# One sweep of the context with a running maximum in the cross-attention of layers 0 and 1

### Which function is being tuned?

```python
x = x + xattn(layernorm(x), ctx, Wq, bq, Wk, bk, Wv, bv, Wo, bo)   # x: 128 x 256, ctx: 12544 x 256

def xattn(x1, x2, Wq, bq, Wk, bk, Wv, bv, Wo, bo):                 # 16 heads of 16
    Q = split_heads(x1 @ Wq + bq)
    K = split_heads(x2 @ Wk + bk)
    V = split_heads(x2 @ Wv + bv)
    scores = einsum('bhqd,bhkd->bhqk', Q, K) / sqrt(16)
    attn = softmax(scores, axis=-1)
    ctx = einsum('bhqk,bhkd->bhqd', attn, V)
    return merge_heads(ctx) @ Wo + bo
```

### What was edited?

`narrow_attention` takes the place of `cross_attention` for layers 0 and 1. The first sweep is gone. While the 7 tiles of one chunk are being attended to, the next chunk's keys and values are made, and its approximate scores: 32 pieces of 128x448 (16 heads, two halves of the chunk), spread over the tiles as 5, 6, 6, 6, 5, 4, 0, each reduced by DVE. GpSimd then forms the new running maximum's three bf16 parts, PE turns them into rows, and DVE copies those. The sum of a chunk stays in one PSUM bank, and is added to `acc` in SBUF, which GpSimd first scales by the exponential of the maximum's change. The low part of the values is folded into the columns of the high one, so a tile's sums take 50 matmuls in place of 32. The second half of each tile's `plo` is computed on GpSimd in place of DVE, and so is the copy of the values' second part (as an addition of zeros). Keys, values, approximate scores and the rows of the maximum share a ring of three PSUM banks; `p32`'s two halves are each tied to one engine. In layer 0, DVE reduces the context's absolute maximum, in place of squares and additions on GpSimd, and layer 3 uses that maximum in place of a square root.

The core of the diff:

```diff
-def cross_attention(core, name, heads, groups, wq, wk, wv, wo, bq, bk, bv, bo, scale):
+def narrow_attention(core, name, wq, wk, wv, wo, bq, bk, bv, bo, scale):
+    ACC, RING0, RINGS = 4, 5, 3
+    TOPS = (5, 6, 6, 6, 5, 4, 0)
...
         @block.gpsimd
+            def value_parts(i, st, t):
+                pool.wait_ge(rest_ready, count(i, TPC, at + 1))
+                nc.gpsimd.tensor_tensor(v[:, st % 2, t, :, dh + 1:AW], left,
+                                        zeros.rearrange("p (h w) -> p h w", h=heads), ALU.add).then_inc(v2_ready, 1)
+                pool.wait_ge(v2_ready, count(i, TPC, at + 1))
+                nc.gpsimd.tensor_tensor(v[:, st % 2, t, :, AW:VW], left, v[:, st % 2, t, :, dh + 1:AW],
                                         ALU.subtract).then_inc(v_ready, 1)
+            def prob_rest(i, st, t):
+                pool.wait_ge(phi_ready, count(i, 2 * TPC, 2 * at + 2 + 2))
+                nc.gpsimd.tensor_tensor(plo[:, at % 2, UW:2 * UW], p32[:, 1], phi[:, at % 2, UW:2 * UW],
+                                        ALU.subtract).then_inc(plo_pool, 1)
+            def slots(i, st, more, loads):
+                for t in range(TPC):
+                    if more:
+                        value_parts(i, st + 1, t)
+                    if loads and t in (2, 4):
+                        lower(i, st + 2, t // 2 - 1)
+                    if t == LAST and more:
+                        step_max(i, st + 1)
+                        prob_rest(i, st + 1, 0)
+                    elif st >= 0 and t < LAST:
+                        prob_rest(i, st, t + 1)
+                    if t == 1 and st >= 0:
+                        acc_scale(i, st)
...
         @block.scalar
+            def probs(i, st, t):
+                for u in range(2):
+                    act.wait_ge(st_full, count(i, 2 * TPC, 2 * at + u + 1))
+                    act.wait_ge(plo_pool if u else plo_ready, count(i, TPC, at + 1))
+                    nc.scalar.activation(p32[:, u], src, ACT.Exp)
+                    nc.scalar.activation(phi[:, at % 2, u * UW:(u + 1) * UW], src, ACT.Exp).then_inc(phi_ready, 1)
...
         @block.vector
+            def top(i, st, t, n):
+                dve.wait_ge(top_in_psum, count(i, PMAX, PMAX * st + n + 1))
+                nc.vector.tensor_reduce(maxima[:, st % 2, h, blk:blk + 1], ps[:, RING0 + at % RINGS, 0:BLK], AX.X,
+                                        ALU.max).then_inc(ring_free, 1)
+            def prob_rest(i, st, t):
+                dve.wait_ge(phi_ready, count(i, 2 * TPC, 2 * at + 1 + 2))
+                nc.vector.tensor_tensor(plo[:, at % 2, 0:UW], p32[:, 0], phi[:, at % 2, 0:UW],
+                                        ALU.subtract).then_inc(plo_ready, 1)
+            def slots(i, st, more, more2, loads):
+                for t in range(TPC):
+                    if t < 2 and more:
+                        key_rest(i, st + 1, t + 2)
+                    if more:
+                        value_rest(i, st + 1, t)
+                        for n in tops_of(t):
+                            top(i, st + 1, t, n)
+                    if FIRST and loads and t in (4, 5):
+                        seen(i, st + 2, t - 4).then_inc(ctx_seen, 1)
+                    if t == LAST and more:
+                        for k in range(2):
+                            rows(i, st + 1, k)
+                    ...
+                        prob_rest(i, st, t + 1)
+                    if t == LAST and st >= 0:
+                        gather(i, st)
...
         @block.tensor
+            def top(i, st, t, n):
+                out = free(i, piece(st - 1, "top", t, n))
+                nc.tensor.matmul(out[:, 0:BLK], qh[rows, h // per, m * P:(m + 1) * P],
+                                 khi[rows, st % 2, h // per, blk * BLK:(blk + 1) * BLK],
+                                 start=True, stop=True).then_inc(top_in_psum, 1)
+            def slots(i, st, more, more2):
+                for t in range(TPC):
+                    if t < 2 and more:
+                        key(i, st + 1, t + 2)
+                    if more:
+                        value(i, st + 1, t)
+                    if t == LAST and more:
+                        shift(i, st + 1)
+                    if t == LAST and more2:
+                        key(i, st + 2, 0)
+                    for u in range(2):
+                        for n in groups3[u]:
+                            top(i, st + 1, t, n)
+                        if scored:
+                            scores(i, *nxt, u)
+                    for n in groups3[2]:
+                        top(i, st + 1, t, n)
+                    if st >= 0:
+                        sums(i, st, t)
+            slots(0, -1, True, True)
+            with pe.Fori(0, LOOPS - 1) as i:
+                for st in range(2):
+                    slots(i, st, True, True)
...
 def l0_xattn(core):
-    cross_attention(core, "l0x", 16, 1, *cross_weights(core, 1), 0.25)
+    narrow_attention(core, "l0x", *cross_weights(core, 1), 0.25)
```

More of the change, by code:

```diff
@@ L148, in split, with tops_of, piece, key_piece @@
     return nc.vector.tensor_tensor(out_lo, src, out_hi.bitcast(F32), ALU.subtract)
-def cross_attention(core, name, heads, groups, wq, wk, wv, wo, bq, bk, bv, bo, scale):
+def narrow_attention(core, name, wq, wk, wv, wo, bq, bk, bv, bo, scale):
     nc = core.nc
-    dh = D // heads
+    heads, dh = 16, 16
     per = heads // DT
[L168 to L179, removed]
-    FIRST = name == "l0x"
[L182 to L195, removed]
+    LOOPS = NCH // 2
+    VW = 3 * dh + 1
+    AW = 2 * dh + 1
+    UW = per * P
+    ACC, RING0, RINGS = 4, 5, 3
+    FIRST = name == "l0x"
+    TOPS = (5, 6, 6, 6, 5, 4, 0)
+    PMAX = 2 * heads
+    LAST = TPC - 1
+    def tops_of(t):
+        return range(sum(TOPS[0:t]), sum(TOPS[0:t + 1]))
+    order = []
+    for t in range(TPC):
+        if t < 2:
+            order.append(("key", t, t + 2))
+        order.append(("value", t, t))
+        order += [("top", t, n) for n in tops_of(t)]
+        if t == LAST:
+            order += [("shift", t, 0), ("shift", t, 1), ("key", t, 0), ("key", t, 1)]
+    PER = len(order)
+    def piece(st, kind, t, n):
+        return PER * (st + 1) + order.index((kind, t, n)) + 2
+    def key_piece(st, hb):
+        return piece(st - 2, "key", LAST, hb) if hb < 2 else piece(st - 1, "key", hb - 2, hb)
+    def top_head(n):
+        hf, m = n // per // 2, n % (2 * per)
+        return hf * per + m % 2 * (per // 2) + m // 4, m // 2 % 2
+    def halves(t):
+        ns = list(tops_of(t))
+        return ns[0:2], ns[2:4], ns[4:]
@@ L245, in cross_attention, with count, tile @@
         ctxT = core.dram["ctxT"].rearrange("(k p) n -> p k n", p=P)
         block = s.ctx.enter_context(nc.Block())
+        def count(i, per_step, extra):
+            return i * (2 * per_step) + extra
+        def tile(st, t):
+            return st * TPC + t
         @block.sync
         def _(sp):
[L250 to L256, removed]
+            sp.dma_start(ctxb[:], ctxT[:, :, 0:CH]).then_inc(ctx_in, 16)
@@ L257, in _ @@
             if core.behind_first_chunks is not None:
                 core.behind_first_chunks(sp, core.w)
[L259 to L279, removed]
+            for c in range(1, NCH):
+                sp.wait_ge(lo_ready, DT * c)
+                if FIRST:
+                    sp.wait_ge(ctx_seen, DT * c)
+                sp.dma_start(ctxb[:], ctxT[:, :, c * CH:(c + 1) * CH]).then_inc(ctx_in, 16)
@@ L281, in _ @@
         @block.gpsimd
         def _(pool):
[L283 to L298, removed]
@@ L318, in _ @@
-            for k in range(DT):
[L319 to L335, removed]
-                        third(*to, t)
+            chain = Chain(pool, pool_chain)
@@ L338, in _ @@
+            for k in range(DT):
+                lower(0, 0, k)
+            slots(0, -1, True, True)
+            with pool.Fori(0, LOOPS - 1) as i:
+                for st in range(2):
+                    slots(i, st, True, True)
+            for st in range(2):
+                slots(LOOPS - 1, st, st == 0, False)
         @block.scalar
@@ L394, in _ @@
-            for hb in range(4):
-                key(0, 0, 0, hb, 6 + hb % 2)
-            with act.Fori(0, PAIRS - 1) as i:
-                for b in range(2):
-                    body_a(i, b)
-            i = PAIRS - 1
-            body_a(i, 0)
-            for k in range(DT):
-                upper(i, 3, k, k_in_psum, i * 8 + 8)
-            for h in range(heads):
-                for kind, n in first_pieces(h):
-                    if kind == "key":
-                        key(0, 0, NCH, n, K_BANK)
-                    else:
-                        first(0, 0, 0, n)
@@ new lines, in first, with factor @@
+            def first(i, st, t):
+                at = piece(st - 1, "value", t, t)
+                act.wait_ge(v_in_psum, count(i, TPC, tile(st, t) + 1))
+                nc.scalar.activation(v[:, st % 2, t, :, 0:dh],
```

(199 more changed lines are left out.)

555 lines of the change are left out of this document (134 added, 421 removed).

### What did one profiled run look like?

The page is one execution under the profiler, slowest core; times in us unless marked ns, Lnnn a source line. Parts: engine busy times, 40 slices in busy tenths (PEclk is TensorE's granted clock), DMA queues, the critical chain, the costliest instruction groups (busy, mean ns, idle before and its releaser), DMA issues. The chain is left out here.

```text
span 3384.7 us, 75577 instructions
## 1 busy us (share of the span) xinstructions
PE 2779.7 (82%) x28871; PEld 2068.7 (61%) x28872; DVE 2409.4 (71%) x3743; ACT 1988.6 (59%) x3044; POOL 623.8 (18%) x787
## 2 busy tenths in 40 slices
PE   4777998895677799999477673599999999999995
PEld 2445766663444567676233562387878787878874
DVE  7997777675699777777522676577777777777773
ACT  2224998893222499999300471276767777777772
POOL 4431222220000122222001330311111111111110
PEclk9898999996698899999699885699999999999997
DMA  3110001001111010000386541100000000000002
GB/s 141 52 59 19 33 22 34 22 2 46 65 54 54 23 33 22 33 22 1 142 314 266 169 135 69 33 13 14 13 14 13 14 13 14 13 14 13 2 2 81
DMA packets 40813, 177.49 MB, mean 52 GB/s; under 512 B 3916, under 2 KB 4172, under 8 KB 35160
## 3 DMA queue, kind: packets, MB, share of 16 engines
q1 hardware_dynamic: 38336, 167.31, 13.9%
q0 software_dynamic: 2048, 6.29, 0.6%
q10 hardware_dynamic: 152, 0.07, 0.0%
HBM read 173.51 MB, written 0.16 MB: 51 GB/s over the span
## 5 line engine op out<-in xcount | busy, mean ns | idle before, releaser
L1222 DVE TENSOR_TENSOR l3x_plo<-l3x_p,l3x_phi 128x512 f16<-128x512 f32 x392 | 290.7, 742 | 120.2 <-ACT l3x_phi L1083 115.2
L491 DVE TENSOR_TENSOR l0x_plo<-l0x_p,l0x_phi 128x1024 f16<-128x1024 f32 x196 | 271.4, 1394 | 124.9 <-ACT l0x_phi L374 124.9
L491 DVE TENSOR_TENSOR l1x_plo<-l1x_p,l1x_phi 128x1024 f16<-128x1024 f32 x196 | 271.4, 1394 | 121.4 <-ACT l1x_phi L374 121.4
L1082 ACT ACTIVATE l3x_p<-psum,l3x_unscale 128x512 f32<-128x512 f32 x392 | 269.1, 686 | 42.0 <-PE psum L1377 39.4
L1083 ACT ACTIVATE l3x_phi<-psum,l3x_unscale 128x512 f16<-128x512 f32 x392 | 266.8, 680 | 0.0
L1204 DVE TENSOR_REDUCE l3x_maxima<-psum 128x1 f32<-128x448 f32 x448 | 256.5, 614 | 0.3 <-PE psum L1351 0.2
L1304 PE MATMUL psum<-l3x_wvh,l3x_chi 128*128 128x256 f32 x784 | 245.9, 314 | 3.3 <-DVE l3x_maxima L1204 2.7
L1189 DVE TENSOR_TENSOR l3x_klo<-psum,l3x_khi 128x448 f16<-128x448 f32 x224 | 139.8, 625 | 137.4 <-ACT l3x_khi L1057 136.4
L546 DVE TENSOR_REDUCE l1x_chunk_max<-psum 128x1 f32<-128x896 f32 x224 | 227.7, 1083 | 10.9 <-PE psum L658 8.8
L546 DVE TENSOR_REDUCE l0x_chunk_max<-psum 128x1 f32<-128x896 f32 x224 | 227.4, 1083 | 10.4 <-PE psum L658 10.2
L1057 ACT ACTIVATE l3x_khi<-psum 128x448 f16<-128x448 f32 x224 | 121.6, 543 | 189.4 <-PE psum L1304 189.2
(11 more groups left out here) (824 smaller groups left out, 8669.6 us busy)
## 6 DMA issues: line engine op xcount, KB each, us to landing
l1f_up<-w_up SPq DMA_DIRECT2D x32, 1024.0 KB, 11.6
l0x_ctx<-ctxT SPq DMA_DIRECT2D x28, 896.0 KB, 4.7
l1x_ctx<-ctxT SPq DMA_DIRECT2D x28, 896.0 KB, 4.7
l1f_down<-w_down SPq DMA_DIRECT2D x32, 512.0 KB, 10.8
l2x_ctx<-ctxT SPq DMA_DIRECT2D x28, 448.0 KB, 3.8
l2x_ctx<-ctx SPq DMA_DIRECT2D x28, 448.0 KB, 3.5
l3x_ctx<-ctxT SPq DMA_DIRECT2D x14, 896.0 KB, 4.6
l3f_w<-mlps SPq DMA_DIRECT2D x3, 2180.0 KB, 8.5
```

The lines of the kernel that those rows point to most:

```text
L491: nc.vector.tensor_tensor(plo[:, tile, cols], p32[:, at % 2], phi[:, tile, cols], ALU.subtract).then_inc(plo_ready, 1)
L1082: nc.scalar.activation(shape(p32[:, at % 2]), src, ACT.Exp, scale=unscale[:, g:g + 1])
L1222: nc.vector.tensor_tensor(plo[:, at % 2], p32[:, at % 2], phi[:, at % 2], ALU.subtract).then_inc(plo_ready, 1)
```

### How fast was the old version?

| | |
|---|---|
| time of the launch, median of 3 | 3375.45 us |
| the profiled execution's own time | 3386.51 us |
| its span in the trace | 3384.7 us |
| mean granted clock of TensorE | 0.923 of full speed |
| PE busy (matmul) | 2779.7 us, 82% |
| DVE busy | 2409.4 us, 71% |
| ACT busy | 1988.6 us, 59% |
| POOL busy | 623.8 us, 18% |

### What was predicted before the run?

GpSimd's 4.8 us plus 1.2 us of excluded DVE work, with handoffs, bound a tile at 6.3 us; 617 plus 30 us against 725 saves 75 a layer, with smaller savings about 175 together: 3200 us, range 3075 to 3330.

### Faster or slower?

Change in run time: +1.6%.

The kernel after takes 3434.6 us (median of 4 runs, 3431.91 to 3438.19) against 3377.22 us before (median of 4): ratio 1.0163, 95% interval 1.0132 to 1.0195. It is slower by 57 us, where 3200 us was forecast. The profiled execution's span is 3432.1 us, at a mean granted clock of 0.897 (before 0.923).

A forecast was written before the change was run, and what follows sets the result against it.

The forecast's parts named there:

- The first sweep is removed: Layers 0 and 1: the first sweep, about 250 us a layer with DVE busy 241 of 253 us, goes away.
- DVE needs 4.9 to 5.2 us a tile: Second sweep, each tile: DVE 4.9 us (5.2 in layer 0); GpSimd's 4.8 plus 1.2 excluded is 6.0, with handoffs 6.3.
- PE's sum: PE in each tile: some 4.5 us busy, plus approximate scores at 0.27 us, 1.25 in all, so up to 5.7 us.
- 98 tiles at 6.3 are 617 us: Second sweep of each layer: all 98 tiles take 6.3 us, 617 us in all, against some 475 us before.
- maximum and scaling: GpSimd in each tile: maximum and scaling take 0.45 us of its 4.8 us.
- The fill step is 30 us: Each layer: the fill step of seven tiles without probabilities takes about 30 us, on top of the 617 us.
- 75 us saved a layer: Layers 0 and 1: 650 us against 725 us for the pair of sweeps, so 75 us saved in each.
- The strongest way to the other side: Exclusion between GpSimd and DVE plus in-order waits reach 7.5 us a tile: about 3430 us; any slower outcome had chance 0.09.

### Why was the prediction wrong?

The forecast was 3200 us (3075 to 3330): in each of the two layers a first sweep of 250 us goes, and the 98 tiles of the second go from 4.85 to 6.3 us each. The kernel takes 3434.6 us, 57 us more than before.

The main cause is the turn of the chunk. Once in 7 tiles the new maximum goes from DVE to GpSimd (three bf16 parts), to PE (rows) and back to DVE (copies) before the next chunk's scores may start, and GpSimd's part stands in its program behind the last tile's half of the low part and two value operations. DVE has the maximum at 435.1 us of the trace, GpSimd begins at 440.5, and PE sits idle for 5.52 us and runs its next matmuls at half the clock. With these GpSimd operations put one tile earlier, and nothing else changed, the kernel took 3301.2 us: 133 us less, and faster than before by 2.3% (ratio 0.9772, interval 0.9726 to 0.9817). That order alone turns a gain of 2.3% into a loss of 1.6%.

Point by point:

- "The first sweep is removed": right. The first exponential of layer 0 starts at 71.8 us, where it was at about 304.
- "DVE needs 4.9 to 5.2 us a tile, PE up to 5.7, GpSimd 4.8, and GpSimd excludes the low part on DVE, so 6.3 us": right in mechanism, and even too high for ordinary tiles. Tiles 2 to 5 of a chunk take 4.8 to 6.0 us, 5.6 on average, and those of the last chunk 4.1. In tiles 3 to 5 GpSimd is busy 5.7 to 5.9 us of 5.8 to 6.0: the exclusion draws out one of its operations in each, by about 0.9 us. PE's sum left out that a tile's sums grow from 32 to 50 matmuls, which take 1.25 us and not 0.80; it did no harm, as PE is busy 5.1 to 5.5 us in these tiles.
- "98 tiles at 6.3 are 617 us": the failed step. It used one figure for all tiles, with the work of the turn spread over seven of them, as "maximum and scaling" within the 0.45 us of GpSimd and the handoffs. A chain of dependent steps at a fixed place is not spread. Measured for layer 0 against 6.3 us a tile: the last tile of a chunk takes 14.9 us, +111 us over 13 chunks; tiles 0 and 1 take 9.0 and 6.9, +43; tiles 2 to 5 give back 38 and the last chunk 15. The sum is +101 us, and the sweep measured 722 us from 71.8 to about 794. In layer 1, with 14.3 us for the last tile and 9.0 for tile 0, the same sum is +94.
- "The fill step is 30 us": too small. In layer 1 the query's parts are done at 907.9 us and the first exponential starts at 952.8, so 45 us, +15; in layer 0 it is 27.9 to 71.8, so 44, +14. With the sweeps that is 224 us for the two layers, of the 235 us by which the forecast missed; the rest is not assigned.
- "75 us saved a layer, 10 to 20 more in layer 0, 10 in both for moving the maximum through DRAM, together 175": these figures add up to 180 to 190. The slip is small beside the miss.
- "The strongest way to the other side is 7.5 us a tile, 3430 us": the time was met, the cause was not. The mean is 7.3 to 7.4 us a tile, but the named exclusion of GpSimd and DVE does not make it: the middle tiles, in which the trace shows it, take 5.8 to 6.0 us. That the number was met is luck. The other half of that sentence, waits in order, did happen, but once a chunk and not in each tile. With both halves of the low part on DVE, so that GpSimd had no large operation left in most tiles, the kernel got slower, 3507.4 us. With the columns earlier as well it took 3400.7, against 3301.2 with half on GpSimd. The half on GpSimd is a gain of 73 to 100 us.

What is still open: with the rows of the maximum left out for 13 of 14 chunks the kernel took 3263.9 us in one run, still 64 over the forecast, and the last tile 8.8 us. Four key blocks, each with a round over PE, ACT and DVE, fall in the last tile and the first two. In five chunks of each layer tile 0, behind the end of the hardware loop's body, takes some 3 us more than in the others, by estimate 15 us a layer. Moving the first of them behind the scores did not help; it cost 67 us (3368.3 against 3301.2 us). PE then waited about 1 us at each turn for the copies of the rows, which the block had covered, and the clock was lower. Whether spreading all four over the middle tiles would was not tried.

### What carries over to other kernels?

A load per tile, taken as an average over the tiles, is a lower bound only; for each place where a result goes around several engines, read off where each step stands in its engine's program, since a small operation waits for all that is written ahead of it. Put the short operations of such a chain as early as their input allows, ahead of bulk work that nobody waits for yet. When several engines are 65 to 85% busy and none is full, look in the list of waits for one of constant length that occurs once per outer step.

### What did the runs show of the hardware?

GpSimd and DVE excluded one another in both directions. In the timeline of the kernel after, GpSimd (first lines) and DVE (last line):

```profile
428.87 2.11 POOL L289 TENSOR_TENSOR l0x_clo<-l0x_ctx,l0x_chi 128x896 fp32r<-128x896 f32 x1
430.94 3.11 POOL L307 TENSOR_TENSOR l0x_plo<-l0x_p,l0x_phi 128x1024 f16<-128x1024 f32 x1
...
429.97 2.08 DVE L515 TENSOR_TENSOR l0x_plo<-l0x_p,l0x_phi 128x1024 f16<-128x1024 f32 x1
```

DVE's low part, 1.22 us alone, began at 429.97 and ended at 432.05, 1.07 us behind the end of GpSimd's operation at 430.98; GpSimd's next one, 2.13 us alone, ended 2.00 us after that. By the Trainium skill ("SBUF — State Buffer", SBUF: two separate sides) the two engines share a pair of ports that one instruction locks as a whole, a DVE operation with two SBUF inputs among them (against a GpSimd operation that reads SBUF, as these do). The trace agrees, with 2.08 and 3.11 us for operations of 1.22 and 2.13. In the three middle tiles of this chunk, in which GpSimd is busy 99% of the time, its operations are drawn out by 0.98, 0.86 and 0.98 us (3.09 against 2.11, 1.53 against 0.67, 3.11 against 2.13). Splitting the work between the two pays all the same: with half of the low part on GpSimd the kernel took 3434.6 us against 3507.4, and with the maximum's columns earlier 3301.2 against 3400.7.

TensorE's clock fell at every turn of the kernel after, in which PE stood idle for 5.5 us, and in three of layer 0's 13 turns of the kernel with the earlier columns, where the wait was 0.5 to 1.3 us. A turn's last tile took 10.5 us at the lower level and 8.9 to 9.0 at the higher one.

Tile 0 of every second chunk, the one behind the end of a hardware loop's body of two chunks, took 10.7 to 11.3 us against 7.6 to 8.1 in the others, some 3 us more. Before, that place cost 0.3 us (5.0 against 4.7), except for the two chunks of layer 0 with 12.0 and 12.4 us. In both kernels PE stands idle there; first the kernel after, then the one before:

```profile
182.66 0.47 PE L591 MATMUL psum<-l0x_chi,l0x_wkh 128*128 128x448 f32 x1 [1.86 <-DVE l0x_klo L476]
...
514.97 0.73 PE L640 MATMUL psum<-l0x_chi,l0x_wkh 128*128 128x448 f32 x1 [5.67 <-issue]
```

The queue that brings instructions moved 16 KB at 180.2 to 181.2 us and again at 183.3 to 184.7 in the first case, and 32 KB at 510.6 to 512.9 in the second. In layer 0 of the kernel after, each tile 0 with the 3 us more has two such fetches and the quicker ones at most one; before, the three that took 5.0 us have none. The clock is at its lower level behind both gaps (matmuls of the same form 0.37 us apart). The bytes fetched as instructions rose from 3.08 to 4.72 MB in the page's list of queues. By the Trainium skill ("Runtime: NRT & Kernel Launch", Instruction fetch mechanics) a taken branch to a far target must wait for a fetch. The times in the traces fit that, though the profile puts the first gap down to DVE's `klo`, and no run here shows that it is the cause of the 3 us; a kernel without the loop was not tried.
